# Zeros of experts 32 to 63 between the row loads, register loads ahead of the biases, biases ahead of the block zeroing

**Trace summary.** The page is one execution under the profiler, slowest core; times in us unless marked ns, Lnnn a source line. Parts: engine busy times, 40 slices in busy tenths (PEclk is TensorE's granted clock), DMA queues, the critical chain, the costliest instruction groups (busy, mean ns, idle before and its releaser), DMA issues.

```text
span 356.4 us, 10606 instructions
## 1 busy us (share of the span) xinstructions
PE 272.5 (76%) x2494; PEld 226.6 (64%) x2494; DVE 267.2 (75%) x1019; ACT 176.8 (50%) x492; POOL 179.0 (50%) x323
## 2 busy tenths in 40 slices
PE   4897889899899771412194999999999999999400
PEld 1664556666676550301081799999999999999400
DVE  5776352579989969787662599998899889898456
ACT  2344644477767554310011466676777776666100
POOL 7014430210477577777740166445776767777300
PEclk9698878999999785555555999999999999999855
DMA  3799999930011111119998754333443343431196
GB/s 59 144 353 354 349 350 292 243 73 2 3 55 56 32 53 53 54 53 203 192 170 189 203 151 118 96 92 88 103 107 101 97 103 99 101 100 40 32 370 210
DMA packets 64432, 49.41 MB, mean 139 GB/s; under 512 B 7482, under 2 KB 60281, under 8 KB 64377
## 3 DMA queue, kind: packets, MB, share of 16 engines
q1 hardware_dynamic: 53386, 36.96, 40.5%
q0 software_dynamic: 4096, 8.53, 7.7%
q10 hardware_dynamic: 6894, 3.29, 4.3%
HBM read 30.46 MB, written 18.29 MB: 137 GB/s over the span
## 4 chain that ended last, share of the span: by engine, by line
PE 63%; DVE 18%; issue 5%; ACTq 5%; ACT 4%; DMA 3%; POOL 1%; DVEq 0%; SPq 0%; POOLq 0%
PE scores L877 9%; PE routed L886 8%; PE context L886 7%; PE turned L877 4%; PE projected L877 4%; PE scores L870 4%; PE scores L687 3%; PE scores L704 3%; DVE h L1644 3%; ACTq L1133 3%; ACTq L1130 2%; PE context L721 2%; PE scores L707 2%; PE scores L858 2%; PE projected L658 2%
## 5 line engine op out<-in xcount | busy, mean ns | idle before, releaser
L534 POOL DMA_INDIRECT dispatched_rows<-experts,pick_row x64 | 64.0, 999 | 24.8 <-issue 17.6
L566 POOL DMA_INDIRECT expert_outputs<-stage_area,block_rows_i x64 | 64.1, 1002 | 18.6 <-POOL block_rows_i L564 17.5
L1161 ACT ACTIVATE stage_area<-scores,stage_area 128x128 f32<-128x128 f32 x128 | 47.0, 368 | 46.3 <-PE scores L877 40.9
L1155 ACT COPY stage_area<-experts 128x258 f32 x128 | 51.6, 405 | 3.4 <-issue 2.1
L877 PE MATMUL scores<-stage_area 128*128 128x128 f32 x256 | 52.3, 286 | 0.5 <-DVE stage_area L1597 0.4
L877 PEld LDWEIGHTS scores<-stage_area 128*128 128x128 f32 x256 | 40.3, 197 | 2.7 <-DVE stage_area L1597 2.6
L1597 DVE COPY stage_area<-scores 128x128 f32<-128x128 f32 x128 | 35.8, 280 | 7.9 <-PE scores L870 7.8
L886 PE MATMUL routed<-experts,stage_area 128*128 x256 | 39.4, 276 | 0.4 <-ACT stage_area L1161 0.4
L886 PE MATMUL context<-experts,stage_area 128*128 x256 | 39.4, 276 | 0.1
L1302 DVE TENSOR_REDUCE stage_area<-scores 128x4 f32<-128x512 f32 x32 | 21.6, 683 | 21.1 <-PE scores L687 21.0
L870 PE MATMUL scores<-ident,stage_area 128*128 128x128 f32 x128 | 34.9, 273 | 0.0
(11 more groups left out here) (274 smaller groups left out, 593.7 us busy)
## 6 DMA issues: line engine op xcount, KB each, us to landing
experts<-in_L_ffn_W_dram SPq DMA_DIRECT2D x12, 1024.0 KB, 11.9
stage_area<-dispatched_rows SPq DMA_DIRECT2D x128, 66.0 KB
dispatched_rows<-pad_rows SPq DMA_DIRECT2D x4, 1056.0 KB
experts<-expert_outputs SPq DMA_DIRECT2D x4, 1024.0 KB, 9.0
experts<-in_L_ffn_W_dram SPq DMA_DIRECT2D x18, 128.0 KB
dispatched_rows<-pad_rows SPq DMA_DIRECT2D x33, 66.0 KB
dispatched_rows<-pad_rows ACTq DMA_DIRECT2D x32, 66.0 KB
experts<-in_L_ffn_W_dram SPq DMA_DIRECT2D x2, 896.0 KB, 11.2
```

The costliest lines, as they stand in the source:

```text
L534: nc.gpsimd.indirect_dma_start(x_rows, bass.IndirectOffsetOnAxis(ap=pick_row[:, c % 2, q, j:j + 1], axis=0), payload[:, c % 2, q, j, :], N ...
L566: nc.gpsimd.indirect_dma_start(y_rows, bass.IndirectOffsetOnAxis(ap=block_rows_i[:, b:b + 1], axis=0), y_blocks[:, b, :], None).then_inc(s ...
L1155: nc.scalar.copy(w_now[:, t % W_BUFS, :], experts[:, bass.ds(e, 1), 0:FF + FC].squeeze(1)).then_inc(s("w1_now"), 1)
L1161: nc.scalar.activation(hT_t[:, t % 2, 0, :], h_bank[0][t % 2][:, 0:128], ACT.Relu, bias=w_now[:, t % W_BUFS, FF:FF + 1]).then_inc(s("hT0"), 1)
```

**Old kernel.**

| what | value |
| --- | --- |
| median of 3 runs | 356.9 us (356.4 to 359.58) |
| the profiled execution, its own time | 358.19 us |
| its span in the profile | 356.4 us, mean granted TensorE clock 0.847 |
| TensorE busy | 272.5 us (76%) |
| VectorE busy | 267.2 us (75%) |
| ScalarE busy | 176.8 us (50%) |
| GpSimd busy | 179.0 us (50%) |
| chain that ended last | TensorE 63%, VectorE 18%, issue 5%, ScalarE's queue 5% |

**Reference program.**

```
v1, i1 = top_k(xt @ g1, 2);                       c1 = softmax weights of 2 of 8 groups
v2, i2 = top_k(einsum('td,gde->tge', xt, g2), 2); c2 = softmax weights of 2 of 8 experts in each group
h = relu(einsum('td,gedh->tgeh', xt, W1) + b1)    # 64 experts, 128 -> 256
y = einsum('tgeh,gehd->tged', h, W2) + b2         # 256 -> 128
out = sum over groups and experts of y, weighed by c2 and c1
```

**Patch.** The pads (zeros) of experts 32 to 63 are no longer issued by ScalarE ahead of the tasks. SyncE issues them in rounds 1 and 2 of its row loads, one behind each row load, and loads eight registers for them twice in a round. Each round waits for the pads of its own sixteen experts. Rounds 1 to 3 are unrolled. TensorE, ScalarE and VectorE load their registers ahead of the biases, VectorE adds bias chunks 0 and 1 ahead of the first memset, and the unused matmuls ahead of task 0 go from 14 to 10.

```diff
@@ -75,11 +75,10 @@
     BLOCK_WORDS, BLOCK_BITS = 43, 7
     EXPERTS_FULL = 48
     FIRST_ROWS = 4
-    WARM, SPINS = 5, 14
+    WARM, SPINS = 5, 10
     W_BUFS = 4
     PR = 8
-    BY_SP = 4
-    PADS_EARLY = 3
+    PADS_EARLY = 4
     LATE = 9
     assert T == P and D == P and FC == 2
 
@@ -403,16 +402,22 @@
                 ge(sp, "rows_kept", (it - 1) * RING + r + 1)
                 sp.dma_start(x_t[:, r, :], x_rows[bass.ds(row, P), :]).then_inc(s(f"tile_loaded{r}"), 16)
 
+            def pad_regs_in(k):
+                sp.load(pad_regs, pad_at[0:1, k * PR:(k + 1) * PR])
+
+            def pad(k, r):
+                row = sp.snap(pad_regs[r], min_val=0, max_val=NE * REGION - P)
+                sp.dma_start(x_rows[bass.ds(row, P), :], pad_rows[:]).then_inc(s(f"padded{k // 2}"), 16)
+
             sp.wait_ge(s("table_ready"), 1)
-            for k in range(BY_SP):
-                sp.load(pad_regs, pad_at[0:1, k * PR:(k + 1) * PR])
+            for k in range(PADS_EARLY):
+                pad_regs_in(k)
                 for r in range(PR):
-                    row = sp.snap(pad_regs[r], min_val=0, max_val=NE * REGION - P)
-                    sp.dma_start(x_rows[bass.ds(row, P), :], pad_rows[:]).then_inc(
-                        s("padded_first" if k < 2 else "padded_rest"), 16)
+                    pad(k, r)
             sp.wait_ge(s("table_ready"), TABLES)
             sp.load(row_regs, tab_r[0:1, 0:RING])
-            sp.wait_ge(s("padded_first"), 16 * (5 + 2 * PR))
+            sp.wait_ge(s("padded_first"), 16 * 5)
+            sp.wait_ge(s("padded0"), 16 * 2 * PR)
             for k in range(2):
                 sp.wait_ge(s(f"dispatched{k}"), 16 * PICKS * sum(ROUTED[k::2]))
             sp.wait_ge(s("combine"), RC)
@@ -424,8 +429,19 @@
                     late_half(sp, NE - LATE + (r - FIRST_ROWS) // 2, (r - FIRST_ROWS) % 2)
             for k in range(RING - FIRST_ROWS, 2 * LATE):
                 late_half(sp, NE - LATE + k // 2, k % 2)
-            sp.wait_ge(s("padded_rest"), 16 * (NE - 2 * PR))
-            with sp.Fori(1, NT // RING) as it:
+            rounds = NE // RING
+            for it in range(1, rounds):
+
+                sp.load(row_regs, tab_r[0:1, it * RING:(it + 1) * RING])
+                sp.wait_ge(s(f"padded{it}"), 16 * 2 * PR)
+                for r in range(RING):
+                    rows_in(it, r)
+                    k = PADS_EARLY + 2 * (it - 1) + r // PR
+                    if k < NE // PR:
+                        if r % PR == 0:
+                            pad_regs_in(k)
+                        pad(k, r % PR)
+            with sp.Fori(rounds, NT // RING) as it:
                 sp.load(row_regs, tab_r[0:1, bass.ds(it * RING, RING)])
                 for r in range(RING):
                     rows_in(it, r)
@@ -859,6 +875,9 @@
                                            combT[:, c % 2, 128 * q:128 * q + 128], b2_sb[:], start=True, stop=True)
                 ins.then_inc(s("bias_ps"), 1)
 
+            regs = [pe.alloc_register(f"expert_p{r}") for r in range(EXPERT_WORDS)]
+            pe.wait_ge(s("table_ready"), TABLES)
+            pe.load(regs, tab_e[0:1, :])
             combine_turned(0)
             for c in range(NCH):
                 if c + 1 < NCH:
@@ -887,11 +906,8 @@
                                            start=(k == 0), stop=(k == FC - 1))
                 ins.then_inc(s("y_ps"), 1)
 
-            regs = [pe.alloc_register(f"expert_p{r}") for r in range(EXPERT_WORDS)]
-            pe.wait_ge(s("table_ready"), TABLES)
             pe.wait_ge(s("experts_in"), 16 * 2 * -(-(NE - LATE) // E))
             pe.wait_ge(s("bias_added"), NCH)
-            pe.load(regs, tab_e[0:1, :])
             pe.wait_ge(s("nearly_sent"), 1)
             for i in range(SPINS):
                 nc.tensor.matmul(scores[:, 2, :], ones[:], ones[:].unsqueeze(1).broadcast_to([P, 4, P]), start=True,
@@ -1122,24 +1138,13 @@
                 ge(act, "bias_ps", c - 1)
                 nc.scalar.copy(combT[:, c % 2, :], scores[0:NE, 2 * (c % 2), :]).then_inc(s("combT"), 1)
 
-            act.wait_ge(s("table_ready"), 1)
             regs = [act.alloc_register(f"expert{r}") for r in range(EXPERT_WORDS)]
 
-            def pads(k):
-                lo = (BY_SP + k) * PR
-                act.load(regs[0:PR], pad_at[0:1, lo:lo + PR])
-                for r in range(PR):
-                    row = act.snap(regs[r], min_val=0, max_val=NE * REGION - P)
-                    act.dma_start(x_rows[bass.ds(row, P), :], pad_rows[:]).then_inc(s("padded_rest"), 16)
-
-            for k in range(PADS_EARLY):
-                pads(k)
+            act.wait_ge(s("table_ready"), TABLES)
+            act.load(regs, tab_e[0:1, :])
             for c in range(NCH):
                 combT_copy(c)
-            for k in range(PADS_EARLY, NE // PR - BY_SP):
-                pads(k)
-
-            act.wait_ge(s("table_ready"), TABLES)
+
             act.wait_ge(s("experts_in"), 16 * 2 * -(-(NE - LATE) // E))
             act.wait_ge(s("b1T"), 2 * FC)
             for k in range(2):
@@ -1161,7 +1166,6 @@
                 nc.scalar.activation(hT_t[:, t % 2, 0, :], h_bank[0][t % 2][:, 0:128], ACT.Relu,
                                      bias=w_now[:, t % W_BUFS, FF:FF + 1]).then_inc(s("hT0"), 1)
 
-            act.load(regs, tab_e[0:1, :])
             for t in range(AHEAD):
                 w1_copy(t)
             for t in range(NT):
@@ -1587,10 +1591,22 @@
 
             for c in range(RC):
                 combine_weights(c)
-            for c in range(NCH):
+            def zeroed(c):
                 lo = c * (NB // NCH)
                 V.memset(y_blocks[:, lo:lo + NB // NCH + (c == NCH - 1), :], 0.0).then_inc(s("blocks_zero"), 1)
-                biases(c)
+
+            regs = [dve.alloc_register(f"block{r}") for r in range(BLOCK_WORDS)]
+            dve.wait_ge(s("table_ready"), TABLES)
+            dve.load(regs[0:32], tab_b[0:1, 0:32])
+            dve.load(regs[32:], tab_b[0:1, 32:BLOCK_WORDS])
+            biases(0)
+            biases(1)
+            zeroed(0)
+            biases(2)
+            zeroed(1)
+            biases(3)
+            zeroed(2)
+            zeroed(3)
 
             def xT_copy(t):
                 dve.wait_ge(s("xT_t_ps"), t + 1)
@@ -1615,11 +1631,7 @@
                                        x_t[:, t % RING, D + 1:D + 2], y_blocks[:, bass.ds(b, 1), :].squeeze(1), ALU.mult,
                                        ALU.add).then_inc(s("y_summed"), 1)
 
-            regs = [dve.alloc_register(f"block{r}") for r in range(BLOCK_WORDS)]
-            dve.wait_ge(s("table_ready"), TABLES)
             dve.wait_ge(s("blocks_zero"), NCH)
-            dve.load(regs[0:32], tab_b[0:1, 0:32])
-            dve.load(regs[32:], tab_b[0:1, 32:BLOCK_WORDS])
             xT_copy(0)
             relu(0)
             xT_copy(1)
```

**Forecast.** TensorE bounds the kernel before; SyncE's rounds 1 and 2 were to lose 9 to 16 us in all, less 3 to 4.5 us gained at the start: 5.5 us slower, 362.4 us, range 354.5 to 370.

**After the run.** The kernel now needs 3.0% more time.

The changed kernel took 368.7 us (median of 4 runs, 367.32 to 370.44) where the kernel before took 358.02 us (356.4 to 359.58): a ratio of 1.0301, 95% interval 1.0228 to 1.0374. It is slower by 10.7 us. The profiled execution took 370.44 us with a span of 368.7 us, 12.3 us over the span of before.

A forecast was written before the change was run, and what follows sets the result against it.

The forecast's parts named there:

- TensorE bounds the kernel before from task 0 on, and the change lets it start up to 7 us sooner.: Start of tasks: 128 tasks at 1.07 us each bound by TensorE; tensor work could start near 190 us.
- 3 to 4.5 us of that are left by task 16.: First round: row 16 leaves SyncE only at 206.99, lands near 209.3; task 16 was turned near 212.5 before.
- Then SyncE takes the gain back and more, 4.5 to 8 us in each of two rounds.: Rounds 1 and 2: SyncE needs 21.6 to 25.1 us each for issues, register loads and landing; TensorE needs 17.1.
- the lower part: Low end of the 9 to 16 us lost less 3 to 4.5 gained: 5.5 us slower, SyncE's loads being short.
- From row 48 on TensorE bounds again.: After rounds 1 and 2: SyncE issues rows alone, and TensorE is the bound again.
- The sum.: Whole kernel: 9 to 16 us lost less 3 to 4.5 gained, taken as 5.5 us slower, 362.4 us.
- The other side: SyncE stays under 17 us a round and 350 us result.: Rounds 1 and 2: fast pads and register loads keep the 7 us early start; faster by over 1% had chance 0.2.
- DMA traffic in the rounds: Part of the experiments' rival C: DMA engines' traffic bounds rounds 1 and 2; shorter register loads leave 367 to 370 us.
- TensorE's clock: Part of rival C: TensorE's low granted clock after a wait bounds rounds 1 and 2; time stays 367 to 370 us.

**Why the prediction was right, and where its sum was off.**

The change is slower because SyncE now issues 32 more DMAs, the pads that write zeros behind the rows of experts 32 to 63, with their register loads, between the row loads of tasks 16 to 47. Those two rounds of SyncE, of 16 row loads each, take 53.0 us where TensorE needs 33.8 for their 32 tasks (tasks 16 to 48 before the change). With these pads and ScalarE's register load given back to their old places and all else of the change kept, the kernel took 354.46 us; with the pads moved in the same unrolled rounds, but the register loads, biases, memsets and unused matmuls as before, it took 367.7 us; the whole change took 368.7 us. The pads' place between the row loads is the main cause of the measured outcome.

- *TensorE bounds the kernel before from task 0 on, and the change lets it start up to 7 us sooner.* Right, and a little low: the first task was turned at 188.96 us instead of 197.35. ScalarE copied the first combine weights 8 us sooner, as it had no pads to issue ahead of them, and TensorE's gap ahead of its unused matmuls fell from 4.7 to 2.2 us.
- *3 to 4.5 us of that are left by task 16.* Too low: 7.2 us were left, outside that range. SyncE's row 16 left 2 us sooner, at 204.95, as row 0 left 2.9 us sooner, and before the change task 16 was turned only at 214.10, not near 212.5.
- *Then SyncE takes the gain back and more, 4.5 to 8 us in each of two rounds.* The mechanism was right; the size was the step that failed. I had put a round at 21.6 to 25.1 us and taken the lower part, since register loads "should be short once traffic is light". The rounds took 27.4 and 25.6 us, both above that range, and the tasks in them lost 10.4 and 8.8 us. The term most at fault is the issues: 32 were put at 16.6 us, 0.52 us each, and took 20.1 us in round 1 and 20.0 in round 2. A row load and a pad took 1.19 us together, not 1.04, which makes 2.4 us in a round, and the rest is mainly the one DMA in each round that took 1.3 to 1.4 us to issue. The 0.52 us had been read from the first 16 row loads, which find their buffers empty and test nothing. A row load of a later round first tests whether its buffer is free: the row loads alone from 257.92 us on follow one another at 0.63 us (seven in 4.12 us), the five from 185.01 at 0.54 (2.48 us). The wait for the round's last pad to land, with the row registers' load in it, took 3.7 and 2.1 us, where 2 to 2.5 was assumed. The two pad register loads of a round took 3.6 and 3.4 us, where the lower part had 3: each took 1.7 to 1.8 us with the DMA engines at 0.42 of their time, against 2.0 to 2.8 us ahead of the tasks in the kernel before, so lighter traffic took off a part only.
- *What set the register load's length.* It read 8 words from a table that began at an odd word. With the table moved to an even word (a multiple of eight) the same load took 0.54 us, and the kernel 363.59 us instead of 368.7. With all 32 words then loaded ahead of the tasks it took 359.74 us. The DMA issues and the waits for landing that are left still leave it slower than before, by a ratio of 1.0081 (1.0033 to 1.0128).
- *From row 48 on TensorE bounds again.* Right: the difference is 12.0 us at task 48 and 12.3 us at task 127.
- *The sum.* Forecast was 5.5 us slower, 362.4 us in all; measured was 10.7 us slower. By the trace it is 7.2 us kept at task 16, less 10.4 and 8.8 us: 12.0 us at task 48 of the profiled execution. The loss of 19.2 us lies above the 9 to 16 forecast and the gain of 7.2 us above the 3 to 4.5. The two misses partly cancelled, so it was in part luck that the time came as near to the forecast as it did.
- *The other side: SyncE stays under 17 us a round and 350 us result.* It did not come. With no pads in the rounds SyncE did 32 row loads in 25.8 us, and even then the kernel took 354.46 us.

Two rivals are to be judged. DMA traffic in the rounds did not bound them: a row landed 2.0 us after its issue, and with the same DMAs and shorter register loads the time fell by 5 us, and by 9 us with no pad register load left in the rounds. The Trainium skill's page "DMA: Bandwidth & Descriptors", section "Anatomy of one DMA — SWDGE (gpsimd) path", puts the fixed cost of a DMA issued through GpSimd at about 2 us, most of it the receipt of the last byte. The row loads, issued by SyncE, took 2.0 us from issue to landing here, which is close to that figure. The other rival is TensorE's clock. The granted clock did fall while TensorE waited for rows. The windows of the changed kernel and of the kernel before over the same tasks (us, busy times of PE, PEld, DVE, ACT, POOL, clock, DMA share, GB/s):

```profile
206.00:259.00 53.00, 41.83 (x290) 38.99 (x288) 33.58 (x131) 23.82 (x65) 18.55 (x41) 0.87 0.42 101
```

```profile
206.00:247.00 41.00, 41.00 (x354) 40.37 (x353) 37.69 (x157) 28.16 (x79) 21.98 (x50) 1.00 0.42 105
```

The mean granted clock was 0.87, a mix of its levels of 1.2 and 2.4 GHz, where it had been 1.00, all at 2.4, and TensorE was still idle for 11 of 53 us. After one wait the four matmuls of a task's second half took 0.85 us instead of 0.45. But SyncE did not once wait for a buffer that a slow task held, so this lay in the shadow of its queue, and from task 48 to task 127 the changed kernel fell back by 0.3 us more. That the slow clock cost nothing at all was not tried by itself.

**What to carry to other kernels.**

An engine's queue that issues the loads of a loop has a budget of one period of that loop. Here 16 tasks gave SyncE 17 us; work that moves into it is to be added up in issues, register loads and waits for landing, each taken from rows in that stretch. Work taken off the critical path of one stage (ScalarE's 32 pads, ahead of the tasks) is not free where it lands: with all of it between the row loads the kernel was 3.0% slower than before, with half of it there and half on ScalarE 0.5% slower, and with none of it there 0.8% faster. And a gain at the start of a stage says nothing until the queue that feeds it can keep up.

**What the runs showed of the hardware that was not expected.**

A register load of SyncE from on-chip memory took a time that depends on where its words begin. From an even word 8 words took 0.54 us, 16 took 1.0 and 32 took 1.9: near 0.06 us a word. From an odd word 8 took 1.79 us and 16 took 3.3: 0.21 us a word. An even start alone doesn't give the short time on every engine: in the kernel before, VectorE's load of 11 words from an even word took 1.31 us, 0.12 us a word, and TensorE's load of 32 words took 2.6 us. The Trainium skill's page "Runtime: NRT & Kernel Launch", section "Instruction fetch mechanics", gives about 200 ns a register, for loads of registers from HBM; SyncE's loads at an odd word here, though from on-chip memory, come near that figure, and those at an even word took a third of it. Only one move of one table was tried, from three past a multiple of eight words to a multiple of eight; whether the boundary that matters is two, four or eight words is open.

What a DMA costs SyncE's queue differs by its kind; the reasons were not tried one by one. Behind a row load a pad, whose address is in a register, was issued 0.53 us later (207.98 to 208.51), and a half of a late expert's weights, whose address is fixed, 0.37 us later (188.17 to 188.54). A row load that first tests whether its buffer is free came 0.63 us behind another, though it waited for nothing, and one that tests nothing 0.54. So a row load and a pad took 1.19 us, a row load of the first round and a weight half 1.0.
